# An adaLN and mixture-of-experts kernel: the hint of the tile loop's jump back takes its outcome from a register

### Which function is being tuned?

```python
x = x + ga * linear_rnn(layernorm(x) * (1 + ca) + sa)       # x: (32, 256, 128) float32
h = layernorm(x) * (1 + cb) + sb
logits = h @ gate_w.T + gate_b                              # 8 experts
vals, idx = top_k(softmax(logits), 2)                       # 2 experts for each of 8192 tokens
y_e = relu(h @ w1[e] + b1[e]) @ w2[e] + b2[e]               # 128 -> 512 -> 128, float32
x = x + gb * sum(vals[e] * y_e for e in idx)
```

### What does the change do?

```diff
+        @contextmanager
+        def tile_loop(eng, turns):
+            on = [eng.engine]
+            head, behind = (f"tiles_{eng.engine.name}_{part}" for part in ("head", "behind"))
+            it = nc.alloc_registers(f"turn_{eng.engine.name}", engines=on)
+            final = eng.alloc_register(f"final_{eng.engine.name}")
+            nc.regs_mov(it, PEEL)
+            nc.br(head, engines=on)
+            with nc.body(head, valid_engines=on):
+                now = nc.snap(it, min_val=PEEL, max_val=MAX_TURNS - 1)
+                eng.reg_alu(final, now + 1, turns, ALU.is_ge)
+                place = eng.mark_branch_hint_location()
+                yield now
+                nc.regs_alu(it, it, 1, ALU.add)
+                eng.br_lt(it, turns, on_true=head, on_false=behind).branch_hint(place, final)
+            nc.switch_bb(behind)
...
-            with nc.Fori(PEEL, turns, engines=[sp.engine], hint_back_edge=True) as it:
+            with tile_loop(sp, turns) as it:
...
-            with nc.Fori(PEEL, turns, engines=[pool.engine], hint_back_edge=True) as it:
+            with tile_loop(pool, turns) as it:
...
-            with nc.Fori(PEEL, turns, engines=[act.engine], hint_back_edge=True) as it:
+            with tile_loop(act, turns) as it:
...
-            with nc.Fori(PEEL, turns, engines=[dve.engine], hint_back_edge=True) as it:
+            with tile_loop(dve, turns) as it:
...
-            with nc.Fori(PEEL, turns, engines=[pe.engine], hint_back_edge=True) as it:
+            with tile_loop(pe, turns) as it:
```

More of the change, by code:

```diff
@@ L13 @@
-from contextlib import ExitStack
+from contextlib import ExitStack, contextmanager
 from itertools import chain
```

### Where does the old version spend its time?

One profiled execution on the slowest core, in us unless ns is written; L12 is line 12 of the kernel. 1 busy time (PEld: TensorE's weight loads), 2 busy tenths in 40 slices (PEclk: granted clock), 3 DMA queues, 4 the chain that ended last, 5 costly groups with the idle time before them and its releaser, 6 DMA issues.

```text
span 448.0 us, 15323 instructions
## 1 busy us (share of the span) xinstructions
PE 374.5 (84%) x4679; PEld 322.7 (72%) x4680; DVE 387.1 (86%) x1100; ACT 320.3 (72%) x992; POOL 185.7 (41%) x213
## 2 busy tenths in 40 slices
PE   1859889689978982469999999999999999999760
PEld 1424555465555871469999999999999998989660
DVE  4899999998998999648999899999999998888660
ACT  1346998796889450158888888888888888778440
POOL 7023311475678477852333333333333333233321
PEclk9997999988898555569999999999999999999895
DMA  7714551131223244551333323333333332232100
GB/s 225 208 47 129 176 189 56 48 144 71 73 106 126 89 153 152 169 170 44 94 103 92 91 77 93 88 90 95 94 92 89 92 89 73 72 89 72 52 22 9
DMA packets 45943, 45.29 MB, mean 101 GB/s; under 512 B 5934, under 2 KB 40575, under 8 KB 45874
## 3 DMA queue, kind: packets, MB, share of 16 engines
q1 hardware_dynamic: 38208, 27.28, 22.5%
q0 software_dynamic: 6592, 16.92, 10.4%
q10 hardware_dynamic: 1074, 0.23, 0.3%
HBM read 24.52 MB, written 20.81 MB: 101 GB/s over the span
## 4 chain that ended last, share of the span: by engine, by line
PE 58%; DVE 24%; issue 8%; ACT 3%; SPq 3%; DMA 2%; POOL 0%; POOLq 0%; ACTq 0%; DVEq 0%
PE bank L1520 8%; PE bank L1521 8%; PE bank L1522 8%; PE bank L1536 7%; PE bank L1537 7%; PE bank L1538 7%; PE bank L1379 4%; DVE xn L929 3%; PE bank L1533 2%; PE bank L1497 2%; DVE hs L943 2%; DVE st L867 2%; DVE st L873 2%; DVE u L939 2%; DVE pay L952 2%
## 5 line engine op out<-in xcount | busy, mean ns | idle before, releaser
L763 ACT ACTIVATE xs<-bank,b1col 128x128 f32<-128x128 f32 x624 | 165.2, 414 | 30.5 <-PE bank L1522 29.8
L598 POOL DMA_INDIRECT out_dram<-tg,midx x78 | 80.9, 1037 | 160.0 <-DVE tg L1308 144.0
L1520 PE MATMUL bank<-xh,w1hi 128*128 128x128 f16 x624 | 112.2, 225 | 3.5 <-issue 3.1
L1536 PE MATMUL bank<-w2hi,xs 128*128 x624 | 112.7, 219 | 0.0
L1537 PE MATMUL bank<-w2hi,w2f 128*128 x624 | 112.6, 219 | 0.0
L1538 PE MATMUL bank<-w2lo,xs 128*128 x624 | 112.6, 219 | 0.0
L1521 PE MATMUL bank<-xl,w1hi 128*128 128x128 f16 x624 | 112.1, 225 | 0.0
L1522 PE MATMUL bank<-xh,w1lo 128*128 128x128 f16 x624 | 112.0, 225 | 0.0
L1288 DVE TENSOR_TENSOR w2f<-xs 128x1024 f16<-128x1024 f32 x78 | 95.6, 1225 | 2.7
L568 POOL DMA_INDIRECT sorted_rows<-pay,idx x64 | 67.0, 1047 | 30.8 <-issue 18.8
L1286 DVE CAST xs<-xs 128x1024 f16<-128x1024 f32 x78 | 55.1, 706 | 19.2 <-ACT xs L763 15.2
(11 more groups left out here) (233 smaller groups left out, 661.2 us busy)
## 6 DMA issues: line engine op xcount, KB each, us to landing
xs<-sorted_rows SPq DMA_DIRECT2D x78, 130.0 KB
xs<-sorted_rows SPq DMA_DIRECT2D x78, 64.0 KB
sorted_rows<-padt SPq DMA_DIRECT2D x5, 582.0 KB, 5.4
w2f<-in_L_ffn_w_dram SPq DMA_DIRECT2D x4, 512.0 KB, 4.0
xs<-in_L_ffn_w_dram SPq DMA_DIRECT2D x4, 512.0 KB, 3.9
xs<-in_L_attn_x_dram SPq DMA_DIRECT2D x3, 512.0 KB, 8.5
out_dram<-tg,midx POOLq DMA_INDIRECT x78
sorted_rows<-pay,idx POOLq DMA_INDIRECT x64, 2.6
```

The source lines that it names most:

```text
L598: pool.indirect_dma_start(out_rows, bass.IndirectOffsetOnAxis(midx[k][:, t:t + 1], 0), yout[k][:, t, :], None, bounds_check=TOK - 1, oob_i ...
L763: ins = act.activation(hf[e][:, cc, t * P:(t + 1) * P], bank[2 * e + cc // 2][:, o:o + P], ACT.Relu, bias=b1col[:, bass.ds(ex[t][e] * HC + ...
L1520: pe.matmul(o, whi, xh[n % 2][:, rows], start=True, stop=False)
L1536: pe.matmul(o, hh[n % 2][e][:, cc, rows], whi, start=False, stop=False)
```

### How fast was the old version?

| what | value |
|---|---|
| time, median of 3 runs | 450.37 us (449.85 to 451.58) |
| the profiled execution | 449.75 us, span 448.0 us |
| TensorE matmul busy | 374.5 us, 84% |
| VectorE busy | 387.1 us, 86% |
| ScalarE busy | 320.3 us, 72% |
| GpSimd busy | 185.7 us, 41% |
| mean granted TensorE clock | 0.903 |
| chain that ended last | TensorE 58%, VectorE 24%, issue 8% |

### Did it help?

New time over old: 0.9898, so faster.

| | before | after |
|---|---|---|
| time, median of 6 runs | 450.62 us (449.85 to 452.06) | 445.99 us (444.38 to 448.81) |
| ratio to before | | 0.9898, 95% interval 0.9861 to 0.9936 |
| span of the profiled execution | 448.0 us | 445.4 us |
| mean granted TensorE clock | 0.903 | 0.905 |

A forecast was written before the change was run, and what follows sets the result against it. Bound by TensorE in the tile loop, with the change acting at its exit: 2.8 us pause plus 0.9 us clock less 0.4 us register work gives 3.3 us, 450.4 to 447.1 us, range 445.6 to 450.3.

The forecast's parts named there:

- The pause is code that is fetched too late.: TensorE's first-layer matmuls of the last tile, behind the loop's exit: the 2.82 us issue wait should go.
- Matmuls behind the pause ran at half clock, worth 0.9 us.: About 17 last-tile matmuls that release ScalarE run at 0.06 instead of 0.11 us each, worth 0.9 us.
- What is gained there goes to the end.: Behind the exit, VectorE, which waited 4.9 us for ScalarE, takes its work 3.7 us earlier; the tail moves too.
- The work at the head of a turn costs 0.1 us a turn, 0.4 in all.: Register instructions at the head of each of four turns, estimated at 0.1 us a turn, 0.4 us in all.
- The sum.: Whole kernel: 2.8 + 0.9 - 0.4 = 3.3 us gained, so 450.4 becomes 447.1 us.
- The null result: Loop exit: fetch ignores the register or the pause has another cause; 450.5 us, chance 0.25 for within 0.5%.
- The forecast's danger, a hint too late for the jumps back: Three jumps back each pause like the 2.8 us one; about 455 us, chance 0.07 for slower.

The follow-up runs named there:

- the one where the clock fell later: Changed loop on all engines, hint register set to 0 ahead of the loop and no comparison per turn, against the kernel before: 450.15 us, 0.9994.

### Why was the prediction right?

Forecast were 447.1 us and a pause removed; measured were 445.99 us at first and 446.0 us again.

- *The pause is code that is fetched too late.* Right, and the main cause of the gain. TensorE stood for 2.82 us behind the sixth matmul of the last tile. With another value in the same register, and otherwise the same program, the pause was 3.37 us and the time 450.35 us. With the old constant hint and 8 needless instructions put ahead of the loop the pause moved 4 matmuls (8 instructions) towards the exit, and with 24 it was gone and the kernel took 445.75 us, 0.9895 of the time before. With no hint at all the block of code moved at 372 us, in the first turn, so it was the hint "likely taken" that held it back. The packet of code moved at 419 to 423 us before, and at 413 to 416 us in the changed kernel, which left the loop at 420.4 us. With the change on TensorE alone the kernel took 446.73 us, with the change on the four others 449.74 us.
- *Matmuls behind the pause ran at half clock, worth 0.9 us.* Right as far as the traces tell. The granted clock, 0.50 before (1.2 GHz), is 1.00 at this place after. From the first scatter of tile 36 of 39 to that of tile 38, which takes in the exit, the time fell by 16.20 - 12.48 = 3.72 us; the pause is 2.82 of it, which leaves 0.90. This is a remainder and not a measured cost of the clock: in the four other kernels with the pause the same subtraction leaves 0.4 to 1.4 us, and 0.4 in the one where the clock fell later.
- *What is gained there goes to the end.* Right. GpSimd's scatter of tile 38 followed 3.7 us earlier, the rest of the program behind it took 14.3 us in both kernels, and VectorE's longest wait for ScalarE there fell from 4.9 to 1.1 us.
- *The work at the head of a turn costs 0.1 us a turn, 0.4 in all.* A little low: a turn went from 12.89 to 13.05 us, 0.16 us, and three turns and the entry add 0.5 us. TensorE's waits at the four heads grew from 1.0 to 1.6 us. Whether the reason given, register instructions, is the whole of it is open. With the register set once ahead of the loop the turn was 12.97 us and the waits 1.5 us, but a register move then stood at the head where the comparison had been, so the form of the hint was not tried alone.
- *The sum.* 3.3 us were forecast. Between two marks around the loop, the first scatters of tiles 28 and 38, the traces give 67.52 - 64.32 = 3.20 us, and the spans 448.0 - 445.4 = 2.6 us. The medians' 4.6 us of the first timing is more than the traces account for, by 1.4 us for which the forecast has no term; the repeat gave 3.4 us. The 1 to 2 us between lie in neither the loop nor its exit, and the spread of whole times (444.4 to 448.8 us for the changed kernel) is wide enough to hold them. What spreads them was not sought.
- *The rivals.* The null result fell with the pause. The jumps back do not pause, with or without a hint: the kernel with no hints has turns of 12.67 to 12.69 us. The forecast's danger, a hint too late for the jumps back, could not have struck here, since nothing needed to be fetched for them. I had missed that this also makes the hint needless: without it the kernel took 444.42 and 444.91 us in two timings, and in the traces the stretch between the two marks is 1.3 to 1.4 us shorter than with the register hint. The whole times do not separate the two kernels: their intervals overlap, and without the hint on TensorE alone the time was 446.03 us.

### What carries over to other kernels?

A hint on a jump back is not free in a loop whose code the engine can hold: here it cost TensorE a late fetch at the exit (2.8 us and a lower clock behind it) and about 0.2 us a turn, and by the traces dropping it was 1.3 to 1.4 us better than making it right. When a pause for "issue" sits a few instructions behind a loop's exit, look for the packet on the instruction queue beside it, and move the code by a few instructions: if the pause moves with them, it is a fetch. Here 24 needless instructions were worth 1%. When an experiment takes an instruction out, compare the pages' counts of executed instructions: three programs here were built otherwise than their source reads, and the counts show it. When whole times scatter by more than the effect, measure between two marks around the change, such as the scatters of given tiles.

### What did the runs show of the hardware?

- A hint is an instruction that TensorE does not hide. The loop's turns were 12.67 to 12.69 us without one, 12.82 to 12.89 with a constant one, and 12.97 to 13.06 with one from a register and the register instruction ahead of it, also in the middle of a turn with matmuls queued.
- The hint "likely taken" keeps the next block from being fetched. With it in all four turns the block behind the exit came at 420 us, when TensorE stood; with it in three of them at 414 us, in the last turn; without it at 372 us, in the first.
- TensorE held three blocks of code, the two of the loop and the one behind it: no packet moved on q8 between 374 and 418 us in the kernel without a hint, over three jumps back.
- The start of the block of code that is missing can be found to the instruction: 13 matmul and weight-load instructions behind the exit before, 12, 11 and 5 with 1, 2 and 8 instructions more ahead of it.
- TensorE stood 2.3 to 3.4 us for the missing block in five kernels. The 16 KB packet itself takes about 1.0 to 1.3 us of that.
- After such a pause the granted clock was 0.50 at once in four kernels, and in a fifth it was 0.85 over the first 2 us.
